# Two cross-attention layers in one kernel: layer 1's first pass in 13 scans of two whole PSUM banks in place of 16, and the products of three key blocks in one burst

## The edit

In layer 1 the scans no longer split a row of 1601 keys into four overlapping chunks of 401. For each head and half of the queries, one scan takes keys 0 to 1023 (two banks of 512). For two halves together, one scan takes keys 1024 to 1535 of each, one in each bank, and gives two maxima. One last scan takes keys 1536 to 1600 (65 keys) of all eight, four in each bank. That is 8 + 4 + 1 = 13 scans, and three partial maxima for each query in place of two. `LEAD` goes from 16 + 12 to 13 + 10 scans, and the pair of banks is chosen by the running number of the scan, as 13 is odd. Of the products, those of the previous group's key blocks 10 and 11 (behind place 1) and 12 (behind place 3) now all stand behind place 2. Layer 0 keeps its scans.

```diff
-          {1: [("prev", 10), ("prev", 11)], 3: [("prev", 12)], 5: [("own", 0), ("own", 1)], 8: [("own", 2), ("own", 3)],
+          {2: [("prev", 10), ("prev", 11), ("prev", 12)], 5: [("own", 0), ("own", 1)], 8: [("own", 2), ("own", 3)],
            11: [("own", 4), ("own", 5)], 14: [("own", 6), ("own", 7)], 16: [("own", 8), ("own", 9)]})
...
-        self.PARTS = 1 if L0 else 2
-        self.W = -(-n // (2 * self.PARTS))
-        chunks = 2 * self.PARTS
-        self.STARTS = [min(self.FIRST + i * (self.W if L0 else self.W - 1), self.LAST - self.W) for i in range(chunks)]
-        assert all(b <= a + self.W for a, b in zip(self.STARTS, self.STARTS[1:]))
-        self.NS = 4 * QB * self.PARTS
+        jqs = 4 * QB
+        if L0:
+            w = -(-n // 2)
+            edges = [(self.FIRST, w), (self.LAST - w, w)]
+            self.SCANS = [[[(jq, *edges[0])], [(jq, *edges[1])]] for jq in range(jqs)]
+            self.LARGEST = 1
+        else:
+            first = [[[(jq, 0, 512)], [(jq, 512, 512)]] for jq in range(jqs)]
+            second = [[[(jq, 1024, 512)], [(jq + 1, 1024, 512)]] for jq in range(0, jqs, 2)]
+            ends = [[(jq, 1536, n - 1536) for jq in range(i, i + jqs // 2)] for i in (0, jqs // 2)]
+            self.SCANS = [scan for u in range(jqs // 2) for scan in (first[2 * u], first[2 * u + 1], second[u])] + [ends]
+            self.LARGEST = 3
+        self.NS = len(self.SCANS)
+        assert self.NG * self.NS % 2 == 0
         self.MSTEPS = 3
-        self.LEAD = self.NS + (8 if L0 else 12)
+        self.LEAD = self.NS + (8 if L0 else 10)
...
-        m_two = sb("m_two", [P, 2, NJ, 2], F32)
+        m_two = sb("m_two", [P, 2, NJ, fast.LARGEST], F32)
...
-                    jq, part = divmod(k, fast.PARTS)
-                    j, qb = divmod(jq, QB)
-                    for i in range(2):
-                        k0 = fast.STARTS[2 * part + i]
+                    for i, parts in enumerate(fast.SCANS[k]):
                         r0, r1 = (0, EXTRA + 1) if L0 else (64 * i, 64 * i + COMBOS * D)
-                        mm = nc.tensor.matmul(max_psum[:, k % 2, i, 0:fast.W], queries[slot][r0:r1, j, qb * P:(qb + 1) * P],
-                                              keys[slot][r0:r1, j % KH, k0:k0 + fast.W], start=True, stop=True)
+                        at = 0
+                        for jq, k0, keys_n in parts:
+                            j, qb = divmod(jq, QB)
+                            mm = nc.tensor.matmul(max_psum[:, n % 2, i, at:at + keys_n], queries[slot][r0:r1, j, qb * P:(qb + 1) * P],
+                                                  keys[slot][r0:r1, j % KH, k0:k0 + keys_n], start=True, stop=True)
+                            at += keys_n
                     mm.then_inc(first_full, 1)
...
-                    jq, part = divmod(k, fast.PARTS)
-                    dve.tensor_reduce(m_two[:, G % 2, jq, part:part + 1], max_psum[:, k % 2, :, 0:fast.W], AX.XY, ALU.max).then_inc(first_free, 1)
+                    parts = fast.SCANS[k][0]
+                    jq, k0, keys_n = parts[0]
+                    buf = max_psum[:, n % 2, :, 0:len(parts) * keys_n]
+                    if fast.SCANS[k][1][0][0] == jq:
+                        at = 0
+                        ins = dve.tensor_reduce(m_two[:, G % 2, jq, at:at + 1], buf, AX.XY, ALU.max)
+                    else:
+                        at = 1 if len(parts) == 1 else 2
+                        largest_of = m_two[:, G % 2, jq:jq + 2 * len(parts), at].rearrange("p (i j) -> p i j", i=2)
+                        ins = dve.tensor_reduce(largest_of.unsqueeze(3), buf.rearrange("p i (j k) -> p i j k", k=keys_n), AX.X, ALU.max)
+                    ins.then_inc(first_free, 1)
```

## The computation

```python
q = (hidden @ Wq + bq).reshape(b, l, 8, 4, 8).transpose(0, 2, 3, 1, 4)      # b 8, l 256
k = (encoder_hidden @ Wk + bk).reshape(b, s, 8, 8).transpose(0, 2, 1, 3)    # s 1601
v = (encoder_hidden @ Wv + bv).reshape(b, s, 8, 8).transpose(0, 2, 1, 3)
scores = jnp.einsum('bkgld,bksd->bkgls', q, k) / sqrt(8) + mask[:, :, None]
attn = jax.nn.softmax(scores, axis=-1)
out = jnp.einsum('bkgls,bksd->bkgld', attn, v)
# then an output projection, a residual and a layer norm
```

## The kernel as it stood

| | |
|---|---|
| median of 3 runs | 1931.71 us (1931.42 to 1931.84) |
| profiled execution, its own time / its span | 1935.8 us / 1934.1 us |
| busy over the span: TensorE / VectorE / ScalarE | 85% / 76% / 65% |
| first-pass scans, both layers (VectorE) | 1280, 1172.1 us busy |
| exponentials, both layers (ScalarE) | 1376, 1042.4 us busy |
| products, both layers (TensorE) | 8192, 557.2 us busy |

### Its profile

The page is one execution under the profiler, slowest core; times in us unless marked ns, Lnnn a source line. Parts: engine busy times, 40 slices in busy tenths (PEclk is TensorE's granted clock), DMA queues, the critical chain, the costliest instruction groups (busy, mean ns, idle before and its releaser), DMA issues. The chain is left out here.

```text
span 1934.1 us, 39480 instructions
## 1 busy us (share of the span) xinstructions
PE 1639.1 (85%) x14756; PEld 745.7 (39%) x14756; DVE 1470.9 (76%) x1966; ACT 1251.0 (65%) x1856; POOL 244.4 (13%) x598
## 2 busy tenths in 40 slices
PE   6998599999857987179999999999999999999975
PEld 5665244444434654023333333333333333333324
DVE  3776567766536653489999999999999999999928
ACT  2333176666716651058888888888888888888870
POOL 2444211111141000100000000000000000000004
PEclk9999599999978998579999999999999999999997
DMA  5998455555342221312222222221222222222103
GB/s 161 273 297 231 98 111 108 111 111 111 76 146 70 101 84 33 95 28 39 40 40 40 40 40 40 39 40 38 40 40 40 39 40 39 40 39 40 30 15 96
DMA packets 231845, 151.89 MB, mean 79 GB/s; under 512 B 159749, under 2 KB 205317, under 8 KB 231638
## 3 DMA queue, kind: packets, MB, share of 16 engines
q1 hardware_dynamic: 225366, 133.21, 29.3%
q0 software_dynamic: 6272, 16.00, 2.7%
HBM read 106.21 MB, written 38.70 MB: 75 GB/s over the span
## 5 line engine op out<-in xcount | busy, mean ns | idle before, releaser
L1291 DVE TENSOR_REDUCE a_m_two<-a_psum 128x1 f32<-128x802 f32 (+1 forms) x1280 | 1172.1, 967 | 180.0 <-PE a_psum L1035 168.0
L1178 ACT ACTIVATE a_probs<-a_psum 128x1024 f32<-128x1024 f32 (+2 forms) x1376 | 1042.4, 806 | 273.4 <-PE a_psum L1072 175.9
L1035 PE MATMUL a_psum<-a_keys,a_queries 48*128 48x401 bf16 (+1 forms) x2560 | 491.6, 341 | 154.1 <-DVE a_m_two L1291 99.0
L1084 PE MATMUL a_psum<-a_probs,a_values 128*32 128x256 f32 (+1 forms) x8192 | 557.2, 387 | 0.1
L1072 PE MATMUL a_psum<-a_queries,a_keys 50*128 50x512 bf16 (+1 forms) x1664 | 406.0, 381 | 25.2 <-ACT a_probs L1178 22.0
L1035 PEld LDWEIGHTS a_psum<-a_keys,a_queries 48*128 48x128 bf16 (+1 forms) x2560 | 137.8, 94 | 514.2 <-DVE a_m_two L1291 262.9
L1084 PEld LDWEIGHTS a_psum<-a_probs,a_values 128*32 128x32 f32 (+1 forms) x8192 | 210.9, 109 | 241.5 <-issue 152.4
L1072 PEld LDWEIGHTS a_psum<-a_queries,a_keys 50*128 50x128 bf16 (+1 forms) x1664 | 112.2, 95 | 127.4 <-ACT a_probs L1178 83.6
L1068 PE MATMUL a_psum<-a_queries,a_keys 99*128 99x256 bf16 x768 | 125.8, 277 | 13.9 <-DMA a_queries<-mrows 7.5
L860 POOL COPY a_values<-a_values_in 128x104 f32<-128x104 f32 (+1 forms) x96 | 33.3, 347 | 817.3 <-PE a_psum L1084 789.5
L253 PE MATMUL proj_psum<-proj_w_v,proj_hT 128*128 128x64 f32 (+2 forms) x480 | 95.7, 344 | 0.0
(11 more groups left out here) (122 smaller groups left out, 915.9 us busy)
## 6 DMA issues: line engine op xcount, KB each, us to landing
a_keys<-kp SPq DMA_DIRECT2D x768, 26.0 KB
proj_hT<-in_ctxT SPq DMA_DIRECT2D x16, 800.5 KB, 9.1
mid_mask<-in_mask SPq DMA_DIRECT2D x16, 800.5 KB, 4.3
kp<-proj_pc_k SPq DMA_DIRECT2D x32, 288.0 KB, 4.6
a_keys<-kp SPq DMA_DIRECT2D x32, 288.0 KB
v<-proj_vals POOLq DMA_DIRECT2D x8, 768.0 KB, 4.9
a_keys<-kp SPq DMA_DIRECT2D x32, 192.0 KB
a_queries<-qp SPq DMA_DIRECT2D x32, 192.0 KB
```

The lines of the kernel that those rows point to most:

```text
L1035: mm = nc.tensor.matmul(max_psum[:, k % 2, i, 0:fast.W], queries[slot][r0:r1, j, qb * P:(qb + 1) * P], keys[slot][r0:r1, j % KH, k0:k0 + f ...
L1084: mm = nc.tensor.matmul(out_psum[32 * j:32 * j + 32, :], values[G % 2][0:rows, fast.FIRST // P + kb, j % KH, :], probs_ring[0:rows, 2 * kb ...
L1178: nc.scalar.activation(probs_ring[0:rows, halves[0]:halves[-1] + 1, :], buf[0:rows, 0:len(halves), :], ACT.Exp).then_inc(probs_ready, 1)
L1291: dve.tensor_reduce(m_two[:, G % 2, jq, part:part + 1], max_psum[:, k % 2, :, 0:fast.W], AX.XY, ALU.max).then_inc(first_free, 1)
```

## A guess before measuring

The prediction took VectorE to bound layer 1's groups: 0.35 us from cheaper scans and 0.45 from smaller gaps make 0.8 us a group, times 64 groups 51 us, so 1881 us, with a range of 1856 to 1916.

## On the chip

Slower: a run takes 1.4% more time than it did.

The changed kernel takes 1957.68 us (median of 4 runs, 1956.81 to 1959.58) against 1931.61 us for the kernel before: a ratio of 1.0143, with a 95% interval from 1.0127 to 1.0158. It is 26 us slower, where 51 us faster was forecast.

What follows compares the result with a forecast made beforehand.

Steps and rivals of the forecast that it cites:

- VectorE bounds it: In layer 1's steady part, VectorE, busy 516 of 560 us, bounds a group of four heads, which takes 16.29 us.
- Three scans fewer save 0.35 us.: In layer 1, a group's scans take 14.63 us in place of 14.98, saving 0.35 us on VectorE.
- The burst of three fits behind two buffered scans, and the gaps fall by 0.45 us.: Two buffered scans cover 2.33 us, about covering TensorE's 1.6 us burst; VectorE's gaps fall by about 0.45 us a group.
- The way to the other side: Long burst leaves ScalarE without scores, TensorE waits for buffers; a 0.9 us stall a group gives 1967 us; chance 0.08.

## Afterwards

### Why the prediction was wrong

A group below is the work on four heads of one batch in layer 1, and there are 64. The forecast had each group 0.8 us faster, 0.35 from fewer scans and 0.45 from smaller gaps on VectorE, and 1881 us in all; the kernel went from 1931.61 to 1957.68 us.

**The step that failed: "VectorE bounds it".** The forecast took VectorE, busy 516 of 560 us, for the bound of the steady part, and counted every saving on it as time. It did hold up the kernel before, but only by 0.41 us of a group of 16.29: with every scan reading half of its elements the group took 15.88 us. So even a VectorE made nearly free could not have given the 0.8. Right below lay a loop of TensorE and ScalarE: TensorE's score matmuls (the fills) wait for a buffer that ScalarE must read, TensorE's products and first-pass matmuls stand in order behind them, and ScalarE waits for the next scores. The forecast's sum had no term for it.

**The main cause of the loss.** The change made this loop longer, from 15.88 to 16.67 us a group (both measured with half the scanning, so nearly without VectorE); the changed kernel's own group is 16.68. It took away VectorE's 0.41 us and put 0.79 us into the loop: 0.4 us a group, times 64 groups, is the 26 us. Three things in it were measured by taking one at a time out of the changed kernel:
- The first-pass matmuls grew from 401 to 512 columns. Cut back to 401 they gave 0.30 us a group (16.68 to 16.38), and the kernel took 1932.0 us. There are three pairs fewer, with as many columns in all, but a pair that TensorE writes between a burst of products and the next fill lies in the loop and takes 0.05 us more, while a pair that fell away where TensorE waits anyway saves nothing. The cut also leaves out about a fifth of the columns, so it is not a pure undoing.
- Thirteen scans spread over a group's 18 places put one scan's matmuls between a burst of products and the turning, the small matmul that turns the maxima for the next fills. Moved behind the turning they gave 0.21 us (16.68 to 16.47), and the kernel took 1941.8 us. Either way they stand ahead of the next fill; the same work of TensorE, from the burst to that fill, took 1.47 us in the one order and 1.26 in the other.
- The burst of three blocks. With the two old bursts the group was 0.22 us shorter (16.46), and the kernel took 1942.2 us.

Together that is 0.73 of the 0.79 us, if they add up, which no run tested.

**"Three scans fewer save 0.35 us."** On VectorE about right: its busy time, worked out for one group, fell by 0.38 us, from 15.01 to 14.63. Both lengths were put a little too high: the new scans take 1.14 us from start to start where 1.165 was forecast, and the old ones mostly 0.90 to 0.91 where 0.936 was read, since five scans in 4.68 us hold the whole of the last one. The saving was not on the path.

**"The burst of three fits behind two buffered scans, and the gaps fall by 0.45 us."** The first half holds: with 13 long scans VectorE costs the group at most 0.02 us, while with the 16 short scans the same burst left it idle for 1.12 us and the kernel took 1957.2 us. But the gaps grew, from 1.15 to 2.06 us a group, since a gap of an engine off the path only shows the wait of another. The longest, 0.70 us, stood behind a score matmul that waited for ScalarE, and then a burst.

**The way to the other side** named a long burst that makes TensorE and ScalarE wait for each other. The mechanism was right in kind; it was priced at 0.9 us, where the burst cost 0.22 in the changed kernel, and two other terms of the loop were missed. That its 1967 us lies near the measured time is in part luck: the high price stands in for the missing terms. It was given a chance of 0.08.

The Trainium skill's page "Perfetto Trace Analysis", section "Identifying the Most-Contended Engine", says that the engine of highest occupancy is the most contended one, to be optimised first; for TensorE it does not go by the busy share of matmuls. That is the reading that failed here: the engine with the highest share gave 0.41 us of 16.29 when its scanning was halved in the kernel before, and 0.02 in the changed one. The measurement decides: with three engines at 92%, 90% and 83%, a share does not name the bound.

Left open: ScalarE's exponentials were not shortened, so how much of the loop each of the two engines holds was not measured.

### What to carry to other kernels

When several engines are each busy over 80% in a stretch, look for a loop before counting savings: follow one engine's starts from place to place, and see which stretches change when another engine is made nearly free. In a loop through an engine that works in order, what stands between a wait's end and the instruction that the other engine needs is paid, be it 0.05 us, while work that stands in a wait is free, and leaving it out saves nothing. Read the starts from piece to piece, too: here the order of the same four pieces alone was worth 0.21 us. Spreading a smaller number of items evenly by a formula moves every item; check which one lands ahead of a hand-over.

### What the runs showed of the hardware

Two matmuls of 48 rows on different halves of the array ran at the same time: in the kernel before the pair took 0.34 us, where each takes 0.34, and its starts lie 3 to 6 ns apart. The Trainium skill, "TensorE: Matmul & The Clock Gate", section "Part 3: Packing small matmuls — row/col tiling", says that matmuls on different tiles of the array overlap and start about 4 ns apart; the trace agrees.

The change between such a pair and a matmul on all 128 rows took longer than going on in kind. In the changed kernel the turning, on 128 rows, started 0.32 us after a pair of 512 columns (1411.62 to 1411.94), while another pair started 0.23 us after one (1412.09 to 1412.32, the fill and the next scan). Behind a burst of products, which are on 128 rows, a pair started after 1.00 us, and the turning, where it came first, after 0.88. The waits view puts the wait ahead of the turning down to ScalarE; but with the pair cut to 401 columns the 0.32 us became 0.27, so it goes with the pair's length. With the scan ahead of the turning its pair has such a change on both sides, and what these two cost more than the steps of the other order, 0.12 and 0.10 us, make up the 0.21 us that the move gave. Why the change takes longer is not shown.
